# Four layers with attention, state-space scans and experts: residual add on TensorE, logits used in PSUM, score maxima by fills of several heads, loads on two queues, steps placed anew

### Which function is being tuned?

```python
x = x + L0_attn(layernorm(x), ...)      # one attention layer with a gated FFN, then three Mamba blocks
x = x + L0_ffn(layernorm(x), ...)       # one of 8 experts per position

# attention: 16 heads of 16, keys and values shared by 4 heads each, causal
s = einsum('bqhd,bkhd->bhqk', q, k) * HD ** -0.5
w = softmax(where(tril, s, -inf))
# Mamba block: state of 16 per feature, scanned over 512 positions
xz = rmsnorm(x) @ win; xc = silu(dwconv(xb)); proj = xc @ wx
h = exp(delta * A) * h + delta * B * xc; y = sum(h * C) + D * xc
x = x + (y * silu(z)) @ wout
# experts
logits = xt @ Wg.T; top1 = argmax(logits)
y = sum over e of (top1 == e) * (gelu((xhat * s_e + b_e) @ W1 + b1) @ W2 + b2)
```

### Which lines change?

The residual x0 is added to the last Mamba block's result by an identity matmul into the same PSUM bank, instead of a 128x1024 VectorE add. The expert choice works on the logits in PSUM, without the tile lg. The maxima of the scores, which were taken per head from three banks (64 reductions and 48 handshakes per sequence), are taken per fill of one bank, which holds 4, 2 or 1 heads of one block of rows (44 of each); one mask matmul serves a fill. The weight loads are split over the queues of SyncE and ScalarE, and the first input is fetched behind them. Nearly all places of steps are new. On GpSimd both shifts move by 10, so its order stays as it was.

```diff
             @block.sync
             def _(sp):
                 sp.wait_ge(s_wd0, 1)
-                for dst, src in loads:
+                for dst, src in loads[0::2]:
                     with nc.allow_non_contiguous_dma(reason="small columns, once"):
                         sp.dma_start(dst, src).then_inc(s_load, 16)
+                sp.dma_start(xio, x[0:1].rearrange("b (c p) d -> p (b c) d", p=P)).then_inc(h_x, 16)
 
             @block.gpsimd
             def _(pool):
...
 
             @block.scalar
             def _(act):
+                act.wait_ge(s_wd0, 1)
+                for dst, src in loads[1::2]:
+                    with nc.allow_non_contiguous_dma(reason="small columns, once"):
+                        act.dma_start(dst, src).then_inc(s_load, 16)
                 act.wait_ge(s_load, 16 * len(loads))
                 act.activation(aneg[:], aneg[:], ACT.Exp).then_inc(s_ae, 1)
 
...
         h_wd = sem("h_wd")
         h_tail = sem("h_tail")
 
-        MAXB = [[(0, 0), (P, 2)], [(0, 3)], [(0, 1)]]
+
+        MAXB = [(0, 0, 4), (1, 0, 2), (2, 0, 1), (3, 0, 1), (2, 1, 1), (3, 1, 1), (1, 2, 2), (2, 2, 1), (3, 2, 1),
+                (2, 3, 1), (3, 3, 1)]
+        NM = len(MAXB) * NKV
         EXPB = [[[0], [1], [2], [3]], [[0], [1], [2], [3]], [[0, 1], [2, 3]], [[0, 1, 2, 3]]]
         EXPN = [len(b) for b in EXPB]
-        NB = 3
+
+        def max_fills(h):
+
+            n = len(MAXB)
+            for f in range(h * NM // NH, (h + 1) * NM // NH):
+                c, first, heads = MAXB[f % n]
+                yield f, f // n, c, 4 * (f // n) + first, heads
+
         EXPT = sum(EXPN) * NKV
 
         def exp_unit(s):
...
                 + [("gate", m) for m in range(FT)] + [("silu",)] + [("up", m) for m in range(FT)]
                 + [("down", m) for m in range(FT)])
         PLACE = {
-            "pe": [-13, -10, -8, -5, -5, -5, -4, -4, 1, 3, 3, 6, 6, 6, 8, 9, 10, 11, 12, 12, 13, 16, 16, 17, 19,
...
-            "act": [-15, -14, -10, -8, -8, -8, -4, -4, -4, -3, 3, 5, 6, 6, 6, 6, 6, 7, 7, 7, 7, 7, 7, 13, 15, 15,
...
-            "dve": [-13, -11, -8, -7, -7, -7, -7, -7, -3, -2, 7, 8, 8, 8, 9, 9, 10, 10, 10, 10, 12, 13, 13, 15,
...
-            "sp": [-17, -15, -13, -12, -11, -8, -7, -7, -5, -5, -1, 0, 2, 8, 8, 9, 10, 12, 13, 13, 13, 13, 13,
...
+            "pe": [-13, -8, -7, -6, -6, -5, -5, -5, -2, -1, 3, 7, 7, 7, 8, 9, 10, 10, 10, 10, 11, 11, 14, 16, 18,
...
+            "act": [-16, -16, -10, -9, -8, -4, -4, -4, -4, -2, 0, 0, 1, 8, 8, 8, 8, 8, 8, 8, 10, 10, 11, 12, 16,
...
+            "dve": [-11, -11, -10, -8, -8, -6, -6, -3, -3, -2, 5, 8, 8, 8, 9, 9, 9, 9, 9, 10, 10, 10, 12, 14, 15,
...
+            "sp": [-15, -13, -13, -9, -8, -8, -8, -8, -8, -5, -3, -3, -3, -2, -1, 0, 2, 2, 2, 3, 3, 4, 5, 6, 11,
...
         assert all(len(v) == len(HEAD) and list(v) == sorted(v) for v in PLACE.values())
 
 
         CHAIN = [("dve", 0, "gated"), ("dve", 1, "added", 0), ("dve", 3, "added", 1), ("pe", 4, "out", 0), ("pe", 5, "out", 1)]
-        BEGIN = [("act", 4, "square"), ("act", 5, "root"), ("pe", 6, "stat"), ("dve", 6, "norm"), ("pe", 8, "xb", 0),
+        BEGIN = [("act", 3, "square"), ("act", 5, "root"), ("dve", 6, "norm"), ("pe", 7, "stat"), ("pe", 8, "xb", 0),
                  ("act", 8, "pad", 0), ("act", 10, "pad", 1), ("pe", 11, "xb", 1), ("act", 11, "zcopy", 0),
-                 ("pe", 13, "z", 0), ("act", 13, "zcopy", 1), ("act", 13, "tap"), ("dve", 13, "conv", 0),
-                 ("act", 14, "silus"), ("dve", 14, "conv", 1), ("pe", 15, "z", 1), ("act", 16, "row"),
-                 ("sp", 18, "keep"), ("act", 18, "soft", 0), ("pe", 19, "rows"), ("dve", 19, "step", 0),
-                 ("pe", 20, "dl", 0), ("dve", 20, "drive", 0), ("sp", 21, "put", 0, 0), ("sp", 21, "put", 1, 0),
-                 ("sp", 21, "spread", 0, 0, 0), ("sp", 21, "spread", 0, 0, 1), ("sp", 21, "spread", 0, 0, 2), ("sp", 21, "spread", 0, 0, 3), ("sp", 21, "spread", 1, 0, 0), ("sp", 21, "spread", 1, 0, 1), ("sp", 21, "spread", 1, 0, 2), ("sp", 21, "spread", 1, 0, 3), ("pe", 21, "dl", 1),
-                 ("act", 21, "soft", 1), ("sp", 25, "put", 0, 1), ("dve", 26, "step", 1),
-                 ("dve", 28, "drive", 1), ("sp", 29, "put", 1, 1), ("act", 31, "diag")]
-        DURING = [("sp", 2, "spread", 0, 1, 0), ("sp", 2, "spread", 0, 1, 1), ("sp", 2, "spread", 0, 1, 2), ("sp", 2, "spread", 0, 1, 3), ("sp", 5, "spread", 1, 1, 0), ("sp", 5, "spread", 1, 1, 1), ("sp", 5, "spread", 1, 1, 2), ("sp", 5, "spread", 1, 1, 3)]
-        EXPERT = [("sp", 1, "x0"), ("dve", 3, "x1"), ("dve", 5, "centre"), ("pe", 6, "mean"), ("pe", 7, "logits"),
-                  ("act", 7, "square"), ("dve", 8, "pick"), ("pe", 9, "var"), ("act", 9, "root"),
-                  ("dve", 10, "scale"), ("act", 10, "root2"), ("dve", 10, "norm"), ("act", 10, "turned"),
-                  ("act", 11, "gelus"), ("dve", 11, "masked"), ("pe", 12, "turn"), ("pe", 14, "up", 0),
-                  ("pe", 14, "up", 1), ("pe", 14, "up", 2), ("pe", 14, "up", 3), ("dve", 14, "final"),
-                  ("sp", 15, "store"), ("act", 15, "fetch"), ("pe", 16, "down"), ("pe", 18, "back")]
+                 ("pe", 13, "z", 0), ("act", 13, "zcopy", 1), ("act", 13, "tap"), ("dve", 14, "conv", 0),
+                 ("act", 14, "silus"), ("dve", 15, "conv", 1), ("act", 15, "row"), ("pe", 16, "z", 1),
+                 ("sp", 18, "keep"), ("act", 18, "soft", 0), ("sp", 18, "put", 0, 0), ("sp", 18, "put", 1, 0),
+                 ("sp", 18, "spread", 0, 0, 0), ("sp", 18, "spread", 0, 0, 1), ("pe", 19, "rows"),
+                 ("dve", 19, "step", 0), ("pe", 20, "dl", 0), ("dve", 20, "drive", 0),
+                 ("sp", 20, "spread", 0, 0, 2), ("sp", 20, "spread", 0, 0, 3), ("sp", 20, "spread", 1, 0, 0),
+                 ("sp", 20, "spread", 1, 0, 1), ("sp", 20, "spread", 1, 0, 2), ("sp", 20, "spread", 1, 0, 3),
+                 ("pe", 21, "dl", 1), ("act", 21, "soft", 1), ("dve", 21, "step", 1), ("sp", 22, "put", 0, 1),
+                 ("dve", 22, "drive", 1), ("sp", 25, "put", 1, 1), ("act", 31, "diag")]
+        DURING = [("sp", 1, "spread", 0, 1, 0), ("sp", 1, "spread", 0, 1, 1), ("sp", 1, "spread", 0, 1, 2),
+                  ("sp", 2, "spread", 0, 1, 3), ("sp", 2, "spread", 1, 1, 0), ("sp", 4, "spread", 1, 1, 1),
+                  ("sp", 4, "spread", 1, 1, 2), ("sp", 7, "spread", 1, 1, 3)]
+        EXPERT = [("sp", 0, "x0"), ("dve", 5, "centre"), ("pe", 6, "mean"), ("act", 6, "square"), ("pe", 7, "logits"),
+                  ("pe", 9, "var"), ("act", 9, "root"), ("dve", 10, "pick"), ("dve", 10, "scale"),
+                  ("act", 10, "root2"), ("dve", 10, "norm"), ("act", 10, "turned"), ("act", 11, "gelus"),
+                  ("dve", 12, "masked"), ("pe", 12, "turn"), ("sp", 14, "store"), ("act", 14, "fetch"),
+                  ("pe", 15, "up", 0), ("pe", 15, "up", 1), ("pe", 15, "up", 2), ("pe", 15, "up", 3),
+                  ("dve", 15, "final"), ("pe", 16, "down"), ("pe", 18, "back")]
 
         def ends_before(i, l):
 
...
             return at
 
 
-        UNITS = {"b": -10, "drive": -13, "decay": -4, "scan": -3, "c": -5, "weigh": -9, "sum": 4}
+        UNITS = {"b": -11, "drive": -3, "decay": -4, "scan": -3, "c": -7, "weigh": 1, "sum": 4}
 
         def run(engine, units, ends, durings, begins, experts, heads):
 
...
                              fin.rearrange("p (c d) -> p c d", c=NC)).then_inc(e_store, 16)
 
             def h_fetch(j):
-                if j > 0:
-                    sp.wait_ge(h_wo, HF * j)
+                if j == 0:
+                    return
+                sp.wait_ge(h_wo, HF * j)
                 sp.dma_start(xio, x[j:j + 1].rearrange("b (c p) d -> p (b c) d", p=P)).then_inc(h_x, 16)
 
             def h_load(j):
...
             sp.wait_ge(e_store, 16 * B)
 
         def pe_program(pe):
-            def project(dst, w, src, cols, n=P):
+            def project(dst, w, src, cols, n=P, end=True):
                 for h in range(HF):
-                    last = pe.matmul(dst, w[:, h, cols:cols + n], src[:, h, :], start=(h == 0), stop=(h == HF - 1))
+                    last = pe.matmul(dst, w[:, h, cols:cols + n], src[:, h, :], start=(h == 0),
+                                     stop=(end and h == HF - 1))
                 return last
 
             def stat(dst, src):
...
                     pe.wait_ge(m_delta, HF * begins_before(i, l))
                 else:
                     pe.wait_ge(m_res, HF * e + j)
-                project(mb[:], wout[:, l], sz[e % 2], j * P).then_inc(m_out, 1)
+                last = project(mb[:], wout[:, l], sz[e % 2], j * P, end=l < NL - 1)
+                if l == NL - 1:
+                    pe.wait_ge(e_x0, 16 * (i + 1))
+                    last = pe.matmul(mb[:], ident[:], hxn[:, j, :], start=False, stop=True)
+                last.then_inc(m_out, 1)
 
             def m_stat_(i, l):
                 e = RANK[i, l]
...
```

(67 more changed lines are left out.)

### Where does the old version spend its time?

How to read it: one execution, slowest core, us unless ns; L and a number is a source line. 1 busy time by engine, 2 the same in 40 slices (tenths; PEclk the granted TensorE clock), 3 DMA queues, 4 the chain that set the end, 5 groups by cost and what they waited for, 6 DMA issues and landing times.

```text
span 9249.4 us, 92985 instructions
## 1 busy us (share of the span) xinstructions
PE 7103.7 (77%) x30224; PEld 2700.4 (29%) x30224; DVE 7346.7 (79%) x8478; ACT 5325.0 (58%) x8387; POOL 6488.7 (70%) x2701
## 2 busy tenths in 40 slices
PE   5677788777778777788777788777788877788754
PEld 2223333223323222333322333322333322333311
DVE  2588888888888878888878888888888888888874
ACT  2455566565566565566565566565566565566542
POOL 0377777767777767777767777766777766777784
PEclk8888899988899888899888899888899988899976
DMA  2244443434443434343444343444443444443331
GB/s 52 74 115 123 118 121 110 128 105 119 118 122 114 122 111 120 113 129 110 117 114 120 111 132 106 117 115 119 117 126 107 118 114 118 119 124 109 114 119 52
DMA packets 668759, 1044.26 MB, mean 113 GB/s; under 512 B 93800, under 2 KB 240976, under 8 KB 668240
## 3 DMA queue, kind: packets, MB, share of 16 engines
q1 hardware_dynamic: 668272, 1038.31, 38.5%
HBM read 859.25 MB, written 178.78 MB: 112 GB/s over the span
## 4 chain that ended last, share of the span: by engine, by line
PE 31%; DVE 29%; ACT 16%; issue 11%; DMA 7%; POOL 4%; SPq 2%; DVEq 0%; POOLq 0%; ACTq 0%
DVE state L1224 9%; PE mb L682 9%; PE hb L682 8%; DVE parts L1346 5%; DMA kst<-qk_parts 5%; ACT prob L1151 4%; DVE state L1217 4%; DVE mb L1254 3%; PE hb L889 3%; ACT dk L975 2%; PE yb L704 2%; PE hb L872 2%; POOL state L1419 2%; PE hb L851 2%; DMA qk_parts<-parts 2%
## 5 line engine op out<-in xcount | busy, mean ns | idle before, releaser
L1419 POOL TENSOR_TENSOR state<-state,crow 128x1024 f32<-128x1024 f32 x1536 | 3758.3, 2453 | 1050.7 <-DVE state L1224 1012.6
L1224 DVE TENSOR_TENSOR_SCAN state<-dk,state 128x512 f32<-128x512 f32 x3072 | 3643.8, 1212 | 394.6 <-ACT dk L975 274.6
L1431 POOL TENSOR_TENSOR state<-urep,brow 128x1024 f32<-128x1024 f32 x1152 | 2796.5, 2428 | 1652.3 <-PE yb L704 836.4
L975 ACT ACTIVATE dk<-drep,aneg 128x511 f32<-128x511 f32 x3072 | 2086.8, 688 | 1622.4 <-DVE state L1224 1609.7
L704 PE MATMUL yb<-state,sum 128*32 128x512 f32 x6144 | 912.9, 669 | 364.2 <-POOL state L1419 364.2
L1346 DVE TENSOR_REDUCE parts<-hb 128x1 f32<-128x128 f32 (+3 forms) x2048 | 846.5, 482 | 264.3 <-PE hb L853 260.2
L851 PE MATMUL hb<-kst,qst 96*128 96x128 bf16 (+3 forms) x2048 | 611.8, 362 | 534.0 <-DMA kst<-qk_parts 339.1
L682 PE MATMUL mb<-xn,win 128*128 128x512 f32 x1536 | 832.5, 668 | 56.9 <-DVE xn L1245 41.2
L1151 ACT ACTIVATE prob<-hb 128x512 f32<-128x512 f32 (+1 forms) x1408 | 715.8, 559 | 80.6 <-PE hb L875 64.7
L682 PE MATMUL mb<-xc,wxd 128*128 128x512 f32 x768 | 523.2, 819 | 237.5 <-DVE delta_pad L1262 165.3
L1217 DVE TENSOR_TENSOR state<-urep,brow 128x1024 f32<-128x1024 f32 x384 | 683.1, 1779 | 0.0
(11 more groups left out here) (170 smaller groups left out, 9859.7 us busy)
## 6 DMA issues: line engine op xcount, KB each, us to landing
drep<-delta_input SPq DMA_DIRECT2D x768, 256.0 KB, 3.7
urep<-delta_input SPq DMA_DIRECT2D x768, 256.0 KB, 4.5
brow<-bc_rows SPq DMA_DIRECT2D x672, 256.0 KB, 3.1
crow<-bc_rows SPq DMA_DIRECT2D x672, 256.0 KB, 3.2
qst<-qk_parts SPq DMA_DIRECT2D x192, 256.0 KB, 9.2
delta_input<-delta_pad SPq DMA_DIRECT2D x192, 256.0 KB, 2.4
delta_input<-mA SPq DMA_DIRECT2D x192, 256.0 KB, 2.0
qk_parts<-parts SPq DMA_DIRECT2D x32, 1152.0 KB, 5.5
```

What stands on the lines that cost most here:

```text
L975: act.activation(dk[:, half, 1:T], drep[bh][:, b + half, 1:T], ACT.Exp, scale=aneg[:, l, g, k:k + 1]).then_inc(u_decay, 1)
L1224: dve.tensor_tensor_scan(v, dk[:, half, :], v, 0.0, ALU.mult, ALU.add).then_inc(u_scanned, 1)
L1419: pool.tensor_tensor(v[:], v[:], over_halves(crow[c % 2][:]), ALU.mult).then_inc(u_weighed, 1)
L1431: pool.tensor_tensor(state[u % NR][:], urep[bh][:, b:b + 2, :], over_halves(brow[c % 2][:]), ALU.mult).then_inc(u_driven, 1)
```

### How long did it take before?

| what | value |
|---|---|
| time, median of three | 9265.67 us |
| profiled execution, its own time | 9251.23 us |
| span of the profile | 9249.4 us |
| VectorE (DVE) busy | 7346.7 us (79%) |
| TensorE (PE) busy | 7103.7 us (77%) |
| GpSimd (POOL) busy | 6488.7 us (70%) |
| ScalarE (ACT) busy | 5325.0 us (58%) |
| 4000 to 4279 us: DVE, PE, POOL, ACT busy | 231.39, 220.29, 204.46, 167.04 us |
| granted TensorE clock, mean | 0.885 |
| SyncE issues the weight loads until (39.66 + 4.04) | 43.7 us |
| TensorE waits for the last weight load | 45.1 us |
| projection by wout, one matmul of 128x512 (TensorE, mean) | 687 ns |
| last of the five comparisons on 128x32 logits (oh, mean) | 191 ns |

### What did the forecast say?

No engine was a pure limit: in-order streams wait for each other over shared PSUM banks, in a 276.5 us turn. 9265 - 160 (32 sequences of 5 us) - 20 (start-up) = about 9085 us, range 8970 to 9215 us.

### What happened to the run time?

The edit saved 1.5% of the run time.

The changed kernel takes 9125.31 us (median of four, 9124.52 to 9129.1) against 9264.81 us for the kernel before on the same chip: ratio 0.9848, 95% interval 0.9836 to 0.9859, 139.5 us less. The profiled execution took 9124.77 us.

A forecast was written before the change was run, and what follows sets the result against it.

The forecast's parts named there:

- 5 us of net gain per sequence: Steady-state turn: 7 us leaves VectorE (residual add, expert choice, reductions), part lost to idle time; 5 us counted, 160 us total.
- 20 reductions save about 2 us: Score maxima on VectorE: 20 of 64 reductions go, each with about 0.1 us fixed cost, so 2 us per sequence.
- TensorE gains two identity matmuls of about 0.69 us: Residual add moved to TensorE: two identity matmuls of about 0.69 us added per sequence, while 20 mask matmuls go.
- Two issuing queues end the loads near 25 us: about 20 us, once: Start-up before the loop: weight issuing, until 43.7 us on SyncE, ends near 25 us with input there; about 20 us saved.
- The new places are the uncertainty: Step order: steps placed too early hold an in-order engine, losing 2 us net per sequence, about 9310 us; slower: chance 0.11.

### Why was the prediction right in its total and wrong in its terms?

**The measured cause.** The change made the kernel 139.5 us faster (9125.31 against 9264.81 us, ratio 0.9848), because the work taken from VectorE and the new order of the steps fit each other: only both together make the turn, the time per sequence, shorter. With all of the code but the old places the kernel was 52 us faster (0.9945); with the new places but the old code it was 73 us slower (1.0078). Added up, that would be 21 us slower. The median turn was 276.5 us before, 276.5 us with the code alone, 278.0 us with the places alone, and 273.0 us with both. Under the old places the code took 248.9 us off VectorE's busy time, and 230.1 us came back as idle time. Under the new places it took off 275.9 us, and only 35.9 us came back.

Part of where it came back was seen. Under the old places the expert stage lost 171.8 us of adds and comparisons on VectorE, and its waits for the mean, the root and the identity matmul grew by 161.9 us; in the change they grew by 71.6 us. The expert's mean now goes to TensorE before the next Mamba step's mean of squares, and VectorE's centring waits 3.9 us over the run instead of 67.0. That this order alone makes the shorter turn is not shown: with the expert stage's places put back this wait was 4.5 us, yet the turn was 279.9 us. Which of the new places count, and what holds the turn at 276.5 or 273.0 us, stays open.

**"5 us of net gain per sequence."** The median turn fell by 3.5 us. The size is near, the sum behind it is not. It was 3.3 us for the residual add, 2 for the expert choice, 2 for the reductions, cut for idle time. Put back one at a time in the changed kernel, the add costs 24 us (0.75 us per sequence) and the copied logits 21 us (0.66), both with a median turn of 273.1 us, so hardly anything in most turns; the reductions per head cost 72 us (2.3), with a turn of 275.7 us. The step that failed is to take a busy time on VectorE for a price: only that of the reductions held. Without the 107.8 us of adds VectorE waits 46.1 us longer for the Mamba residuals and 16.5 us longer for the root, and 90.4 us longer in all; the 57 us that the copied logits' two comparisons and product cost are mostly made up later in the turn. The single prices do not add up either: with the start-up they make 126 us, but all of the code together is worth about 213 us under the new places (1.0078 against 0.9848).

Nor is all of VectorE's lighter load work that was taken away. Its busy time fell by 295.5 us in all; the 384 products of the scan phases that both kernels do on VectorE fell by 94.8 us (1532 instead of 1779 ns on average). The prediction had no term for this.

**"20 reductions save about 2 us."** Right: busy time fell by 53.1 us, 1.7 us per sequence, and the wait for the fills by 7.8 us. With the places of before the fills alone were worth 28 us and left the turn at 276.5 us, so here too the order decided how much came through.

**"TensorE gains two identity matmuls of about 0.69 us."** Their busy time was priced, their input was not. They must wait for the load of x0, which the vector add could do later: VectorE waits 193.8 us for the Mamba residuals, against 147.7 us with the add put back. With the expert stage's places of before, the kernel took 9330.99 us with this load where the change has it, and 9834.98 us with it one place later on SyncE's queue, 504 us more. There TensorE's identity matmuls waited 13.39 us for x0 in one turn and 415.8 us over the run, against 1.0 us in the change.

**"Two issuing queues end the loads near 25 us: about 20 us, once."** Mis-sized: 9.4 us, of which 5.8 from the loads (39.3 instead of 45.1 us) and the rest from the input's transfer, which no longer follows them. Halving the number of issues per queue did not halve the time: an issue of the `aneg` loads took 9.13 / 12 = 0.76 us on one queue and 6.71 / 6 = 1.1 us on each of two. The page "DMA: Bandwidth & Descriptors" of the Trainium skill, section "Issuing engines are not separate DMA queues", says that all queues run on the same 16 engines and that a second one saves only issuing time. This trace agrees as far as it goes: SyncE's issuing of weights ended 6.7 us earlier (37.0 instead of 43.7 us), and the weights were there 5.8 us earlier.

**"The new places are the uncertainty", priced at 2 us per sequence lost.** The risk was real: with the old code they lost 73 / 32 = 2.3 us. That they would add 139.5 - 52 = 87.5 us to the gain with the new code was in no term. That the total came near is luck: the gain left out here offset the add, the choice and the loads, which were counted too high.

### What carries over to other kernels?

Where in-order engines hand work round, freeing one of them shows first as a longer wait at its next meeting point; look there for what the other engine does just before (here a mean of another step, put first), and move that as well. Judge a change of work and a change of order together: either alone can look small or bad. Measure the length of one turn beside the whole time: here it stayed at 276.5 us while the busiest engine lost 3% of its work, and only both changes together shortened it. When an operation moves to another engine, ask when its operands must be there now, and what stands before their load in the queue.

### What was not expected of the hardware?

In the kernel before, VectorE's comparison of 128x32 took 193 ns at least and 2131 ns at the median while both inputs lay in SBUF; in the change it took 199 to 200 ns throughout with one input in PSUM. With the logits copied back to SBUF in the changed order, the slow time was spread over three instructions (673, 840 and 850 ns mean). The add of 128x1024 with both inputs in SBUF took 1225 ns at least and 3444 ns at the median, the same shape with one input in PSUM 1220 ns. GpSimd's products of about 2.4 us keep it busy 70% of the time. The add took 1225 and 1226 ns in the two turns in which no such product ran beside it. The comparison took 193 ns in the one turn without a product; in the 31 others it began during one and ended 46 to 50 ns after it. The page "SBUF — State Buffer" of the Trainium skill, section "Who interferes with whom", says that a VectorE instruction with two SBUF inputs contends with a GpSimd instruction that reads SBUF, for ports that are an exclusive lock. The trace agrees: the excess of 1.9 us and 2.2 us is less than one product. VectorE's own products of the scan phases also have both inputs in SBUF. Without any edit of theirs they took 683.1 us before and 588.3 us in the change, 641.2 us with all the code under the old places, and 609.0 us with the new places and the old code.

In one turn of the kernel with all the code and the old places, TensorE waited 1.31 us for the centring; the 7.8 us behind the logits had a granted clock of 0.61, so they ran partly at 1.2 and partly at 2.4 GHz, and four projections took 3.78 us. In a turn of the change without that wait the clock was 1.00 and they took 1.98 us. Over all turns the stretch had 0.62 there, 0.82 in the change and 0.72 in the kernel before, so in most turns the change too ran part of it at 1.2 GHz, and what lowers the clock there stays open.
